# Gated cross-attention and mixture-of-experts block: the low halves of the shared weights move from VectorE to GpSimd, and two loads move one chunk

**Profiler page.** How to read it: one execution, slowest core, us unless ns; L and a number is a source line. 1 busy time by engine, 2 the same in 40 slices (tenths; PEclk the granted TensorE clock), 3 DMA queues, 4 the chain that set the end, 5 groups by cost and what they waited for, 6 DMA issues and landing times.

```text
span 553.7 us, 13254 instructions
## 1 busy us (share of the span) xinstructions
PE 531.2 (96%) x4244; PEld 346.7 (63%) x4244; DVE 418.6 (76%) x915; ACT 304.8 (55%) x593; POOL 230.1 (42%) x218
## 2 busy tenths in 40 slices
PE   7988899999999997999999999999999999999997
PEld 4666677565555664655666666666666656656564
DVE  0466878857879999977888888888888537677775
ACT  3435766862345454554777777777777633333332
POOL 3004556444322222245443344344432045667660
PEclk9999999999999998999999999999999999999999
DMA  8997353359815030012333333333333132374442
GB/s 216 298 384 265 114 191 115 128 170 356 260 41 171 0 96 0 1 39 67 107 107 105 99 116 105 104 102 116 106 99 87 58 107 76 94 247 136 131 148 74
DMA packets 51212, 72.44 MB, mean 131 GB/s; under 512 B 5840, under 2 KB 41232, under 8 KB 51152
## 3 DMA queue, kind: packets, MB, share of 16 engines
q1 hardware_dynamic: 42928, 51.49, 28.3%
q0 software_dynamic: 6528, 17.83, 11.4%
q10 hardware_dynamic: 1696, 2.32, 1.4%
HBM read 49.60 MB, written 22.02 MB: 129 GB/s over the span
## 4 chain that ended last, share of the span: by engine, by line
PE 67%; DVE 17%; issue 5%; DMA 4%; SPq 3%; POOL 1%; ACT 1%; DVEq 0%; ACTq 0%; POOLq 0%
PE bank L1501 20%; PE bank L1611 17%; PE bank L1522 10%; PE bank L1637 9%; PE bank L1621 4%; DVE WR L1153 4%; PE bank L1595 3%; DMA X<-in_x 3%; DVE ROWS L1087 2%; DVE G L1138 2%; SPq L398 2%; DVE X L1114 1%; PE bank L1364 1%; DVE ROWS L1083 1%; DMA xrow<-STAGE 1%
## 5 line engine op out<-in xcount | busy, mean ns | idle before, releaser
L1501 PE MATMUL bank<-XTC,WS 128*128 128x512 f16 x768 | 176.5, 380 | 1.0 <-DVE ROWS L1240 0.5
L1501 PEld LDWEIGHTS bank<-XTC,WS 128*128 128x128 f16 x768 | 73.9, 98 | 79.4 <-issue 1.5
L562 POOL DMA_INDIRECT ROWS<-xrow,idx x72 | 78.0, 1083 | 95.5 <-PE bank L1595 84.1
L1611 PE MATMUL bank<-WR,XTB 128*64 x432 | 100.1, 381 | 0.5 <-DVE STAGE L1246 0.5
L1611 PE MATMUL bank<-STAGE,XTB 128*64 128x512 f16 x432 | 100.1, 381 | 0.0
L801 ACT ACTIVATE STAGE<-WR 128x1024 f16 x72 | 76.8, 1066 | 18.5 <-PE bank L1637 18.2
L579 POOL DMA_INDIRECT ROWS<-yrow,posi x64 | 62.9, 983 | 55.9 <-DMA yrow<-ROWS 26.8
L723 ACT ACTIVATE SIL<-bank 128x512 f32<-128x512 f32 x63 | 37.3, 593 | 68.9 <-PE bank L1501 67.6
L1611 PEld LDWEIGHTS bank<-WR,XTB 128*64 128x64 f16 x432 | 44.7, 110 | 43.4 <-issue 7.1
L1522 PE MATMUL bank<-WS,GS 128*128 128x256 f16 x516 | 64.4, 276 | 2.9 <-DVE X L1114 2.8
L1138 DVE SCALAR_TENSOR_TENSOR G<-bank,SIL 128x512 f32<-128x512 f32 x63 | 43.3, 687 | 25.2 <-ACT SIL L723 24.9
(11 more groups left out here) (178 smaller groups left out, 893.3 us busy)
## 6 DMA issues: line engine op xcount, KB each, us to landing
WR<-in_routed_w SPq DMA_DIRECT2D x39, 256.0 KB, 6.3
yrow<-ROWS SPq DMA_DIRECT2D x72, 128.0 KB, 1.7
X<-in_x SPq DMA_DIRECT2D x4, 1024.0 KB, 16.0
xrow<-STAGE SPq DMA_DIRECT2D x8, 512.0 KB, 3.0
xtd<-STAGE SPq DMA_DIRECT2D x8, 512.0 KB, 2.6
out<-X SPq DMA_DIRECT2D x7, 512.0 KB, 3.3
WR<-in_shared_w SPq DMA_DIRECT2D x3, 1024.0 KB, 13.8
WR<-in_ctx_t SPq DMA_DIRECT2D x3, 768.0 KB, 14.6
```

Source lines behind the costliest of these rows:

```text
L562: pool.indirect_dma_start(out=XG[:, u, :], out_offset=None, in_=xrow, in_offset=bass.IndirectOffsetOnAxis(ap=idx[:, b:b + 1].bitcast(U32), ...
L1501: last = pe.matmul(acc[:, :], WS[:, wx, at:at + P], XTC[:, u, xx, k, :], start=(k == 0 and m == 0), stop=(k == KD - 1 and m == 2))
L1611: last = pe.matmul(bank[u][part, :], XTB[:, b % 4, xx, k, part], w[s], start=(k == 0 and m == 0), stop=(k == KD - 1 and m == 2), tile_posi ...
```

**Timings so far.**

- time, median of 3 runs: 557.39 us (556.83 to 557.61)
- the profiled execution's own time: 555.48 us
- its span: 553.7 us
- TensorE busy: 531.2 us (96%)
- VectorE busy: 418.6 us (76%)
- ScalarE busy: 304.8 us (55%)
- GpSimd busy: 230.1 us (42%)
- mean granted clock of TensorE: 0.997

**Task.**

```python
x = x + tanh(g_xattn) * cosine(layernorm(x) @ Wv.T + bv, ctx @ Wt.T + bt)   # per batch of 256 tokens
h = layernorm(x)
shared = (silu(h @ shared_w1) * (h @ shared_w2)) @ shared_w3                # 256 -> 1024 -> 256
scores = sigmoid(h @ router_w)                                             # 16 experts, top 2
routed = sum over the chosen experts of gate_e * swiglu_e(h)
x = x + tanh(g_ffn) * (shared + routed)
```

**Modification.** ScalarE, after it has written the high fp16 part of the scaled weights, scales the staged fp32 weights in place as well (a second operation over the same 768 columns), and only then signals. GpSimd subtracts the high part from these scaled weights to give the low part; VectorE's eight operations, which multiplied and subtracted in one, are gone. GpSimd does part c-1 behind the addition of chunk c and the cut of chunk c-1. TensorE waits for six of the eight low parts ahead of its first hidden product (these hold w1 and w2), and for all eight ahead of the first product with w3. In SyncE's program, the two loads of the first transposed halves (XTC) stand behind four stored chunks instead of three; their wait is still on three.

```diff
+        WEIGHTS12 = -(-W3S // WP)
...
-            with sp.Fori(0, 3) as c:
+            with sp.Fori(0, 4) as c:
                 store_chunk(c)
             sp.wait_ge(st_xt, 3 * 16)
             for u in range(2):
                 sp.dma_start(XTC[:, u, :, :, :].rearrange("p a k n -> p (a k n)"),
                              xtd[u * P:(u + 1) * P, :]).then_inc(ld_xtc[u], 16)
 
-            with sp.Fori(3, NC) as c:
+            with sp.Fori(4, NC) as c:
                 store_chunk(c)
...
+            def weights_lo(c):
+
+                pool.wait_ge(ws_hi, c + 1)
+                at = slice(c * WP, (c + 1) * WP) if isinstance(c, int) else ds(c * WP, WP)
+                pool.tensor_tensor(WS[:, 1, at], SHST[:, at], WS[:, 0, at], ALU.subtract).then_inc(ws_lo, 1)
+
             add_attention(0)
             with pool.Fori(1, NC - 2) as c:
                 add_attention(c)
                 cut(c - 1)
+                weights_lo(c - 1)
             add_attention(NC - 2)
             cut(NC - 3)
+            weights_lo(NC - 3)
+            weights_lo(NC - 2)
             add_attention(NC - 1)
             cut(NC - 2)
+            weights_lo(NC - 1)
             cut(NC - 1)
...
             def weights_hi(c):
 
-                act.activation(WS[:, 0, ds(c * WP, WP)], SHST[:, ds(c * WP, WP)], ACT.Copy, scale=WSCALE)\
+                act.activation(WS[:, 0, ds(c * WP, WP)], SHST[:, ds(c * WP, WP)], ACT.Copy, scale=WSCALE)
+                act.activation(SHST[:, ds(c * WP, WP)], SHST[:, ds(c * WP, WP)], ACT.Copy, scale=WSCALE)\
                     .then_inc(ws_hi, 1)
...
-            def weights_lo(c):
-
-                dve.wait_ge(ws_hi, c + 1)
-                dve.scalar_tensor_tensor(out=WS[:, 1, ds(c * WP, WP)], in0=SHST[:, ds(c * WP, WP)], scalar=WSCALE,
-                                         in1=WS[:, 0, ds(c * WP, WP)], op0=ALU.mult, op1=ALU.subtract)\
-                    .then_inc(ws_lo, 1)
-
...
             with dve.Fori(1, LAST - 1) as c:
                 attend(c)
-                weights_lo(c - 1)
                 statistics2(c)
                 deviations2(c)
                 inverse_norm(c + 1)
                 normalise2(c)
-            weights_lo(LAST - 2)
             attend(LAST - 1)
-            weights_lo(LAST - 1)
             statistics2(LAST - 1)
             deviations2(LAST - 1)
             inverse_norm(LAST)
             normalise2(LAST - 1)
-            weights_lo(LAST)
...
-            pe.wait_ge(ws_lo, NC)
+            pe.wait_ge(ws_lo, WEIGHTS12)
             pe.wait_ge(v_sq, NC)
             pe.wait_ge(vn_sq, NC)
             hidden(0, 0, 0, first=True, load=16)
...
             router(LAST, bank[6][:, P:2 * P])
             pe.wait_ge(x2t, 2 * NC)
+            pe.wait_ge(ws_lo, NC)
             late_rows(0)
```

**After the run.** New time over old: 1.0061, so slower.

The changed kernel is slower: 560.98 us as the median of 15 runs, against 557.39 us before (15 runs beside them). The ratio is 1.0061, 95% interval 1.0041 to 1.0080, or 3.4 us. Executions some 2 to 4% longer, with a lower mean granted clock where it is on record, are left out of every ratio here. The profiled execution took 560.63 us, with a span of 558.9 us (553.7 before). In code and in rows, `...` stands for lines left out.

What follows compares the result with a forecast made beforehand. The prediction took an 8.5 us loop per attention chunk through TensorE, ScalarE and VectorE as the bound, with the low parts off it. Three edges, 0.3 + 0.3 + 0.55, gave about 1.15 us: 556.2 us, range 555.1 to 557.5.

Steps and rivals of the forecast that it cites:

- the claim that GpSimd has room: Attention chunks: GpSimd idles over 3 us before each pair of additions, and a subtraction of 768 columns should take about 1.6 us.
- The first edge: Start, at 51.27 us: VectorE's 3.01 us wait for ScalarE's first weights goes, conversions become four; an estimated 0.3 us gain left.
- The second edge: GpSimd's additions shorten from 3.22 to 2.51 us; cuts, stores and loads come 0.3 us earlier, shortening the 0.66 us row-store stall.
- moving the loads alone: Loads issued a chunk later, without shorter GpSimd additions: would only move the 0.66 us stall for the row store.
- The third edge: Last chunks: two weight operations no longer precede the last attention products and normalisation; about 0.55 of TensorE's 0.78 us wait goes.
- The sixth low part: GpSimd's sixth part of the weights' low parts: ready before 100 us, when TensorE wants it.
- The rival that the prediction named: Chunks: ScalarE's extra 0.8 us delays attention products 0.4 us; additions staying 3.22 us lengthen six chunks by 0.2; slower 0.10.

**Why the prediction was wrong.**

The forecast was a gain of about 1.15 us, to 556.2 us. Measured was a loss of 3.4 us (ratio 1.0061, interval 1.0041 to 1.0080). A chunk below is 512 tokens in the attention stage, and its period the time from its transposes on TensorE to those of the next.

**The main cause.** GpSimd's subtraction of the low parts (1.65 us a chunk) runs just when VectorE has a small operation on the critical path, the floor of the value norms, which is held to the end of GpSimd's instruction: begun at 84.52, it ended at 85.16 us, with the subtraction ended at 85.13. It took 0.63 to 1.07 us in four chunks and 0.26 in a fifth, 0.17 where GpSimd was free. That closes a loop over GpSimd: 1.29 us from the start of the normalisation to that of the attention products, 1.06 to the additions, 2.46 for them, 2.08 for the cut, 1.65 for the subtraction, 0.43 to the next normalisation, in sum 8.97 us. It is longer than TensorE's loop of 8.5 us, so three of the five periods behind the first took 9.0 us, one 9.39, and the last, with two subtractions in a row, 9.78. From the transposes of chunk 1 to those of chunk 6 it came to 46.20 us instead of 43.47. With the same subtractions on GpSimd, but behind the normalisation, the operation took 0.17 us, the period at full clock was 8.50 us and the kernel was level with the one before (ratio 1.0000, 0.9984 to 1.0016), although ScalarE's second operations were all there. With ScalarE's second operation left out and GpSimd's subtraction where the change put it, the period stayed at 8.98 us.

At full clock the profiles add up like this: 2.7 us lost in the chunks by the held operation, 0.35 won in the first period, about 2.4 in all. With dummy products that kept the clock up, the loss over many executions was 0.47%, 2.6 us. The other 0.8 us of the 3.4 would be the clock's, but the two intervals overlap.

**The step that failed** was the claim that GpSimd has room, so that its new subtraction costs nothing. Its idle of over 3 us per chunk and the 1.6 us for the subtraction (measured 1.65) were right; what was not asked is which VectorE instructions run at that moment, and the hold on them was put at nothing. The path in the prediction even went over the operation that was held: the row at 90.00 us that it called VectorE's reciprocal is the floor of the value norms (0.18 us), one step ahead of the reciprocal. The profile of before had a hint in a row that the prediction did not use. Timelines of GpSimd and VectorE there:

```profile
78.58 2.13 POOL L520 TENSOR_TENSOR STAGE<-STAGE 128x1024 f16<-128x1024 f32 x1
```

```profile
80.18 0.56 DVE L910 TENSOR_SCALAR ve<-mv 128x4 f32<-128x4 f32 x1
80.97 0.17 DVE L878 TENSOR_SCALAR vn<-vn 128x4 f32<-128x4 f32 x1 [0.24 <-ACT vn L636]
```

Two operations of the same form on 128x4 numbers took 0.56 and 0.17 us. The first ended at 80.74, with GpSimd's cut at 80.71; it was held as well, but 0.24 us ahead of need. GpSimd work of 1.65 us appended to that cut would run from about 80.7 to 82.4 us, over the second, which began at 80.97. The prediction had used the reverse, additions of 3.22 us beside VectorE's weight operation and 2.5 without it, as a gain, and had not turned it round. In every run the held small operations ended 0.01 to 0.03 us behind GpSimd's instruction. The Trainium skill states a cause in "SBUF — State Buffer", Who interferes with whom: GpSimd's SBUF ports are VectorE's second pair, taken for a whole instruction, and a VectorE operation that needs them (a tensor-scalar in a two-port mode, or two SBUF inputs against a GpSimd read) waits. The ends of the held operations in the trace agree with it, and so does the floor written with two SBUF inputs, which was held just as long (0.64 us, ratio 1.0066). In which mode the tensor-scalar operations ran, no run here shows.

**The first edge** was 0.3 us at the start, where VectorE no longer waits 3.01 us for ScalarE's first weights. It was right in size but not in what else the change did there. At full clock the first period took 9.57 us instead of 9.92, a gain of 0.35. But ScalarE's four operations (0.73 us apart) stood ahead of the value squares. Without the second scaling the period was 8.47 us, so the scaling cost 1.1 us of a possible gain of 1.45. And TensorE stood idle 2.07 us up to 53.89 us; in the profiled execution the granted clock was 0.50 from about 54 to 60.6 us, and the period was 11.86. With dummy products in that idle the profile had the clock at 1.00 and the period at 9.57, but over many executions gave only 0.14% (1.0047 against 1.0061, overlapping intervals). The prediction had no term for the clock. The difference of the two ratios is 0.8 us, and neither its size nor that it is more than noise is settled.

**The second edge**, 0.3 us off VectorE's stall for the row store because GpSimd's additions get shorter, did not come as thought. The additions did fall, from 3.22 to 2.50 us. The stall was 0.66 us before and was not seen in the changed kernel, with its longer periods, nor in the run with the later subtractions alone. In the run with both the dummy products and the later subtractions it was 0.98 us, one chunk later, not shortened though the additions took 2.5 us: there it had only moved, as forecast for moving the loads alone. **The third edge**, 0.55 us at the last normalisation, since no weight operation of VectorE stands ahead of it, was there once nothing was held: the last period fell from 8.93 to 8.38 us with the later subtractions, and TensorE's wait from 0.78 to 0.23. In the changed kernel it was drowned: a normalising operation was held behind the second of the two subtractions, that step took 2.38 us instead of 1.38, and TensorE waited 1.62 us instead of 0.78. The sixth low part, forecast ready before 100 us, came near 103, still ahead of the first product of the shared expert at 106.72.

**The rival that the prediction named**, ScalarE's extra 0.8 us ahead of the scales with additions that stay at 3.22 us (558.6 us), is real but was not what made the changed kernel slow: there the additions took 2.50 us. It appeared when the low parts went back to VectorE and ScalarE kept its second operation: additions of 3.22 us, the attention products waiting 0.71 us for the scales, periods of 8.8 to 9.1 us, ratio 1.0054. There too the delay reached the path through an operation held by GpSimd's cut: VectorE's step ahead of the floor ended at 85.87 us, the cut at 85.84. ScalarE's half alone cost 0.54%, GpSimd's alone 0.14% (interval through zero, since its better start pays for most of its longer chunks), both 0.61%. Whether the two add up cannot be told from these intervals. Neither is a fixed price: with the subtractions later, both halves together cost nothing measurable. Against the changed kernel, leaving out ScalarE's second operation gave back 0.47%, and in its profile the periods of 9.0 us stayed and the first one was shorter. Moving the subtractions gave back 0.61%, and the periods fell.

**What to carry to other kernels.**

Idle time of GpSimd is no free slot: before you append work to it, look which VectorE operations run in that window and what hangs on them. Small VectorE operations that take three times as long beside GpSimd as alone (here 0.56 and 0.17 us) are the sign, even where they cost nothing yet. If the work must go there, give it a wait that starts it behind the critical operations: here a semaphore wait ahead of the subtractions was worth 0.6% (1.0061 to 1.0000), while moving them back to VectorE brought nothing that can be told from noise (1.0054).

Before calling an engine's added work off the path, sum the loop that passes through it from one use of a buffer to the next: here 8.97 us against 8.5. All of it but the length of the subtraction stood in rows of the kernel before, once the small operation at the end of GpSimd's cut is read as held.

**What the runs showed of the hardware.**

- VectorE's operation on 128x4 numbers takes 0.17 us alone and up to 1.07 us beside GpSimd's subtraction of 128x768 numbers in the changed kernel; where it is held, it ends 0.01 to 0.03 us behind it. The statistics on VectorE (0.75 us a pair) and the reciprocals (0.18 and 0.15 us, at 103.07 and 103.17 us beside the second of the two subtractions) are not stretched beside GpSimd, nor are scalar-tensor-tensor operations with one input in PSUM (1.66 us for four, 1.65 alone). The reverse also holds: GpSimd's two additions take 3.22 us when VectorE's weight operation with two SBUF inputs comes between, and 2.5 us otherwise; VectorE's operation then takes 1.58 us instead of 0.95.
- The granted clock differs between executions of one program. In the profile of before it was at half for about 3 us from 213 us; in other profiles also within 9 to 17, within 34 to 44 or within 54 to 63 us. Of the executions that enter the ratios and have a record of the clock, a mean of 0.996 or more was met in 22 of 53 of the kernel before and the one without ScalarE's second scaling, and in 3 of 35 of the four kernels that have it without dummy products; with them in 5 of 17. So falls are more frequent with ScalarE's second operation, but those up to 44 us lie ahead of the first of these operations (51.0 us in the changed kernel), and that TensorE's idle of 2.07 us makes the others is not shown.
